# Two transformer layers with routed experts: dense x buffers, another order of loads, eleven more zero products

### What is the reference?

```python
def reference(x, ctx_768, ...):
    x = x + _L0_xattn_ref(_layernorm(x), ctx, ctx, Wq, bq, Wk, bk, Wv, bv)   # one head, 32 keys
    x = x + _L0_ffn_ref(_layernorm(x), ...)       # gated cell, one step for each of the 2 batches
    x = x + _L1_xattn_ref(_layernorm(x), ctx, w_q, w_k, w_v, w_o, b_o)       # 16 heads of 64
    x = x + _L1_ffn_ref(_layernorm(x), w_gate, W1, b1, W2, b2)               # 8 experts, top 2, gelu
    return x

def _L0_ffn_ref(x, wf, uf, bf, ...):
    def step(c, xt):
        ft = sigmoid(xt @ wf.T + c @ uf.T + bf)
        it = sigmoid(xt @ wi.T + c @ ui.T + bi)
        gt = tanh(xt @ wc.T + c @ uc.T + bc)
        return ft * c + it * gt
    c_final = scan(step, c0, x)
    return tanh(x @ wo.T + c_final @ uo.T + bo)
```

### Which lines change?

x is loaded into a dense buffer `x0` (a view of space that is used later) instead of the strided rows of `rows`; the first addition reads `x0` and writes `x`. The result is written to the dense `xn` and stored from there. SyncE's queue now has both halves of x and `wk1` directly behind `setup0`; ScalarE's queue has both halves of `xT`, then `gate_T`. The loads of w1, w2 and b2 are issued after `wo1` has landed. Eleven more products of zeros are issued: two at the start, four before the first turn of the probabilities, one behind it, and four ahead of the turn of the normalized x. In the expert stage VectorE copies the first turned slot after two normalized slots instead of four.

```diff
-WARM_UP, WARM_KEYS, WARM_COPY = 8, 2, 6
+WARM_UP, WARM_KEYS, WARM_COPY, WARM_FIRST = 10, 2, 6, 4
...
+        x0 = hT0.rearrange("p b (t d) -> p b t d", d=D)
...
             sp.dma_start(setup0[:, :], i["setup0"]).then_inc(setup0_in, 16)
-            sp.dma_start(x[:, 0], x_v[0]).then_inc(x_in[0], 16)
-            sp.dma_start(xT[:, 1], i["xT"][:, 1]).then_inc(xT_in[1], 16)
-            sp.dma_start(gate_T[:, :, :], i["gate_T"]).then_inc(gate_in, 16)
+            for b in range(B):
+                sp.dma_start(x0[:, b], x_v[b]).then_inc(x_in[b], 16)
+            sp.dma_start(wk1, i["wk1"]).then_inc(wk1_in, 16)
             sp.dma_start(wv1, i["wv1"]).then_inc(wv1_in, 16)
...
             sp.dma_start(setup2[:, :], i["setup2"]).then_inc(setup2_in, 16)
+            sp.wait_ge(wo1_in, 16)
             sp.dma_start(w1[:, :, :], i["w1"]).then_inc(w1_in, 16)
...
-                sp.dma_start(out_v[b], x[:, b]).then_inc(out_done, 16)
+                sp.dma_start(out_v[b], xn[:, b]).then_inc(out_done, 16)
...
             act.dma_start(setup1[:, :], i["setup1"]).then_inc(setup1_in, 16)
-            act.dma_start(x[:, 1], x_v[1]).then_inc(x_in[1], 16)
-            act.dma_start(wk1, i["wk1"]).then_inc(wk1_in, 16)
+            act.dma_start(xT[:, 1], i["xT"][:, 1]).then_inc(xT_in[1], 16)
+            act.dma_start(gate_T[:, :, :], i["gate_T"]).then_inc(gate_in, 16)
             act.dma_start(bo1[:, :], i["bo1"].partition_broadcast(P)).then_inc(bo1_in, 16)
...
-            def stay_busy(n):
+            def stay_busy(n, at=1):
                 for _ in range(n):
-                    mm(bank(1), zeros[:, 0:P], zeros[:, :])
+                    mm(bank(at), zeros[:, 0:P], zeros[:, :])
...
             keys_values1(5, wk1, wk1_in, range(0, 4))
+            stay_busy(WARM_FIRST)
             turn_probs0(0)
+            stay_busy(WARM_FIRST // 4)
             attend0(0)
...
+            stay_busy(WARM_FIRST, 3)
             pe.wait_ge(xn_ready, 1)
             turn_x(xn, 0)
...
-            take_moments(0)
+            take_moments(0, x0)
...
-                v.tensor_tensor(x[:, b], by_tile(bank(b)), x[:, b], ALU.add).then_inc(added0, 1)
+                v.tensor_tensor(x[:, b], by_tile(bank(b)), x0[:, b], ALU.add).then_inc(added0, 1)
...
             dve.wait_ge(b2_in, 16)
-            for n in range(FIRST_ROWS):
+            normalize_slots(0)
+            normalize_slots(1)
+            take_xgT(0)
+            for n in range(2, FIRST_ROWS):
                 normalize_slots(n)
-            take_xgT(0)
...
-                    last = v.scalar_tensor_tensor(out=x[:, 0, t, :], in0=back[:, k, 0, D * t:D * t + D],
+                    last = v.scalar_tensor_tensor(out=(x, xn)[k][:, 0, t, :], in0=back[:, k, 0, D * t:D * t + D],
...
-                v.tensor_tensor(x[:, 1], by_tile(back[:, k, 1]), x[:, 1], ALU.add).then_inc((first_added, res_ready)[k], 1)
+                v.tensor_tensor((x, xn)[k][:, 1], by_tile(back[:, k, 1]), x[:, 1], ALU.add).then_inc(
+                    (first_added, res_ready)[k], 1)
```

More of the change, by code:

```diff
@@ L839, in done, with take_moments @@
                 dve.wait_ge(dve_step, steps[0])
-            def take_moments(b):
+            def take_moments(b, values):
                 for t in range(T):
-                    last = v.bn_stats(stats[:, b, t, :], x[:, b, t, :])
+                    last = v.bn_stats(stats[:, b, t, :], values[:, b, t, :])
                 done(last)
@@ L886, in _ @@
             dve.wait_ge(x_in[1], 16)
-            take_moments(1)
+            take_moments(1, x0)
             def shift0(b):
@@ L926, in _ @@
             dve.wait_ge(added0, 1)
-            take_moments(0)
+            take_moments(0, x)
             add0(1)
@@ L930, in _ @@
             dve.wait_ge(added0, 2)
-            take_moments(1)
+            take_moments(1, x)
             normalize(1, 1)
```

### Where does the old version spend its time?

The page is one execution under the profiler, slowest core; times in us unless marked ns, Lnnn a source line. Parts: engine busy times, 40 slices in busy tenths (PEclk is TensorE's granted clock), DMA queues, the critical chain, the costliest instruction groups (busy, mean ns, idle before and its releaser), DMA issues.

```text
span 169.9 us, 2873 instructions
## 1 busy us (share of the span) xinstructions
PE 131.6 (77%) x803; PEld 104.5 (62%) x803; DVE 88.0 (52%) x297; ACT 64.8 (38%) x182; POOL 75.0 (44%) x86
## 2 busy tenths in 40 slices
PE   7975999899999998896746928868397799997000
PEld 2764779364587667683316828857396799996000
DVE  6828516622379999968644105552240556642052
ACT  1102004454436644689321125231522545564050
POOL 0303023100021873859677735737476556556200
PEclk9996557699999999999695795999959789999955
DMA  5999996000000000022022220201212120010154
GB/s 145 307 268 379 425 428 243 0 0 0 0 0 0 4 0 2 0 67 64 0 55 55 49 47 19 59 16 47 46 29 46 25 41 30 31 36 0 38 211 123
DMA packets 8223, 14.17 MB, mean 83 GB/s; under 512 B 1230, under 2 KB 5710, under 8 KB 7952
## 3 DMA queue, kind: packets, MB, share of 16 engines
q1 hardware_dynamic: 5376, 9.81, 16.8%
q0 software_dynamic: 1472, 2.59, 7.0%
q10 hardware_dynamic: 1360, 1.60, 3.2%
HBM read 11.88 MB, written 2.56 MB: 85 GB/s over the span
## 4 chain that ended last, share of the span: by engine, by line
PE 49%; DVE 13%; DMA 12%; POOL 9%; issue 6%; another core or an unknown queue 6%; DVEq 1%; ACTq 1%; ACT 1%; POOLq 0%
PE psum L532 45%; DMA wk<-in_wk 7%; PE psum L535 3%; POOL row_hot L333 3%; DMA late<-returned 2%; POOL xg L349 2%; POOL probs L321 2%; DVE small L966 2%; DMA xg<-table,fetch 2%; DVE rows L1181 1%; DMA returned<-y_out,dest 1%; DVE xgT L1149 1%; DVEq L1134 1%; DVE shifted L973 1%
## 5 line engine op out<-in xcount | busy, mean ns | idle before, releaser
L513 ACT ACTIVATE hT<-psum,setup 128x128 f32<-128x128 f32 x92 | 26.3, 369 | 43.1 <-PE psum L532 32.3
L532 PE MATMUL psum<-xgT,w_now 128*128 128x128 f32 x184 | 29.2, 310 | 9.4 <-DVE xgT L1149 9.4
L357 POOL DMA_INDIRECT returned<-y_out,dest x23 | 24.4, 1060 | 21.6 <-DVE y_out L1153 17.6
L532 PEld LDWEIGHTS psum<-xgT,w_now 128*128 128x128 f32 x184 | 26.3, 220 | 10.8 <-DVE xgT L1149 10.8
L532 PE MATMUL psum<-w,hT 128*128 x184 | 27.6, 300 | 4.8 <-ACT hT L513 3.7
L532 PEld LDWEIGHTS psum<-w,hT 128*128 128x128 f32 x184 | 25.5, 213 | 5.6 <-issue 5.5
L349 POOL DMA_INDIRECT xg<-table,fetch x23 | 22.5, 979 | 7.9 <-issue 6.7
L1153 DVE TENSOR_TENSOR y_out<-psum,b 128x128 f32<-128x128 f32 x23 | 6.7, 291 | 34.4 <-PE psum L532 24.3
L300 POOL TENSOR_SCALAR var_eps<-rows 128x4 f32<-128x4 f32 x7 | 1.8, 257 | 41.7 <-DVE rows L846 41.7
L532 PE MATMUL psum<-zeros 128*128 128x512 f16 x42 | 13.7, 482 | 1.2 <-DVE zeros L863 1.2
L1137 DVE COPY w_now<-w 128x512 f32 x23 | 10.1, 438 | 4.8 <-issue 2.8
(11 more groups left out here) (154 smaller groups left out, 209.3 us busy)
## 6 DMA issues: line engine op xcount, KB each, us to landing
w<-in_w SPq DMA_DIRECT2D x2, 2048.0 KB, 14.4
table<-rows SPq DMA_DIRECT2D x2, 260.0 KB, 3.7
gate_T<-in_gate_T SPq DMA_DIRECT2D x1, 512.0 KB, 9.0
wq<-in_wq SPq DMA_DIRECT2D x1, 512.0 KB, 10.9
wo1T<-in_wo1T SPq DMA_DIRECT2D x1, 512.0 KB, 11.6
wo<-in_wo SPq DMA_DIRECT2D x1, 512.0 KB, 12.7
b<-in_b SPq DMA_DIRECT2D x1, 512.0 KB, 17.1
late<-returned SPq DMA_DIRECT2D x2, 256.0 KB, 3.8
```

The source lines that it names most:

```text
L357: pool.indirect_dma_start(out=returned, out_offset=bass.IndirectOffsetOnAxis(ap=dest[:, n:n + 1], axis=0), in_=y_out[:, n, :], in_offset=N ...
L513: nc.scalar.activation(hT[:, n % 3, c, :], bank((5, 7)[n % 2])[:, P * c:P * c + P], ACT.Gelu, bias=b1[:, bass.ds(which, 1), c]).then_inc(g ...
L532: return nc.tensor.matmul(o, lhsT, rhs, start=start, stop=stop, skip_group_check=True)
```

### What were the times without the change?

| | |
|---|---|
| median of 3 runs | 171.82 us (171.37 to 174.75) |
| profiled execution | 171.81 us, its span 169.9 us |
| mean granted TensorE clock | 0.863 |
| busy share: PE, DVE, ACT, POOL | 77%, 52%, 38%, 44% |
| chain that ended last, by engine | PE 49%, DVE 13%, DMA 12%, POOL 9%, issue 6% |
| largest DMA piece of that chain | wk<-in_wk, from 2.34 us, 12.06 us long |

### What did the forecast say?

The start was taken as bound by loads, then by TensorE, mostly at half clock; with the clock up, VectorE's chain limits. Terms 3 + 4 + 2 - 2 + 1.3 = 8.3 us gave 163.5 us, range 158.0 to 169.0.

### Faster or slower?

The edit saved 2.8% of the run time.

The changed kernel takes 166.3 us (164.66 to 167.13, 10 runs) against 171.62 us before: a ratio of 0.9724, interval 0.968 to 0.9768, so 2.8% faster. Executions of one kernel fall into faster and slower ones, and the ratio compares only the faster ones, so it lies a little above the 0.969 of the two medians. The traced execution took 165.13 us, near the fastest; its span is 163.3 us, and its mean granted clock is 0.898 against 0.863.

The account below looks back on a forecast made before the run.

Parts of the forecast that it names:

- The start 3 us sooner: First attention: x second and third on its queue, wk1 landing near 10 us, so it starts about 3 us sooner.
- 4 us of gain by the clock: TensorE's two stretches, 13 us of work: if the clock stays at 1.00 for a good part, VectorE's chain limits; 4 us.
- 2 us of cost of the nine zeros: Chain around the first attention: zeros cost 0.22 to 0.45 us each, 2 to 4 us, about half in waits; 2 lost.
- The gate products at full clock, 2 us: Six gate products behind the first attention, 4.54 us before: full clock would save another 2 us.
- The experts, 1.3 us: Expert stage: first product could start near 88.4 instead of 90.76; the next still waits for VectorE, so 1.3 us gained.
- The dense store and the end: End of the kernel: dense stores there are worth little; no size given.
- the way to the other side: Clock stays at 0.50 despite early wk1, zeros eat the 3 us, experts' gain is lost in a later wait: 172.8 us.
- the feared 4 us of cost: In the way to the other side: the nine zeros cost their full 4 us on a TensorE without gaps.

### Why was the prediction right in direction, and which of its steps were off?

**What decided it.** The forecast was 8.3 us faster, 163.5 us, within 158 to 169; measured was 166.3 us against 171.62. The main cause is the nine zero products around the first attention, together with the earlier loads. With the zeros TensorE's granted clock is back at 1.00 from about 17.4 us on. Without them the otherwise changed kernel took 174.13 us (172.72 to 175.38), with them and the old expert order 169.08 us (167.88 to 170.31); without them the clock was 0.50 from 13 to 36.8 us, and the second attention came 7.42 us later. The zeros alone in the kernel before, with its late loads, brought the second attention from 50.49 to 47.20 us; with the earlier loads it came at 44.69. Which of the nine lift or hold the clock is open: in one trace without the first four it came back at 18.4 us and fell again at 25.3.

**The start 3 us sooner: too high, 1.95 us measured without the cost of the zeros.** The forecast let the first attention start 3 us sooner, because x and wk1 land earlier. The loads came as forecast: wk1 landed at 10.0 us (issued at 2.09, landed 7.9 later), and the scores were taken up at 10.48 instead of 12.98. But the key products, for which wk1 is needed, began at 13.16 instead of 14.45, only 1.29 us sooner. The step left out gate_T: TensorE's program has products with gate_T ahead of the key products, and ahead of these TensorE had stood already before the change, 0.85 us until 11.59. Now gate_T, moved to the other queue, landed at about 12.2 us, and TensorE stood 0.99 us until 12.28. Then four zeros at the slow clock held up the first turn of the probabilities by 1.71 us, though its input was ready at 13.05; it came at 15.96 instead of 16.20. So the start gained 0.24 + 1.71 = 1.95 us without the zeros' cost. With that cost almost nothing is left: in three more traces with the same start the turn came at 16.46 to 17.20. The Trainium skill, "Trainium Kernel Development and Optimization", section "Key Constraints", says that loads issued from different engines run on the same 16 DMA engines and interleave. The trace agrees in so far as the other queue gained gate_T nothing: its 512 KB took 10.1 us to land on ScalarE's queue, against 9.0 us on SyncE's before.

**The clock and the zeros: about right in size, off in the way.** Forecast were 4 us of gain by the clock and 2 us of cost of the nine zeros. From the first turn to the gate products it took 14.62 us before and 10.76 after, 3.86 us less. In these 10.76 us the four zeros ahead of the turn of the normalized x cost 0.86 us (24.57 to 25.43, with the input of that turn ready at 23.37); the one zero behind the first turn fell into a wait, since the value product came 0.78 us behind that turn with it and 0.79 us without it. So the clock gave 3.86 + 0.86 = 4.72 us, and the zeros cost 1.71 + 0.86 = 2.57 us: one of the nine fell into a wait, and not half of their time.

The way was another. The forecast let the gap ahead of the key products close and the clock stay at 1.00. The gap shrank, to 0.99 us, but the clock fell to 0.50 at 13.9 us all the same and came back at 17.3 us, behind five of the zeros. With early loads and without the nine zeros, TensorE stood 0.82 us at about 12 us and 0.37 us at about 15 us, then worked without a gap up to 30 us, and the clock did not come back in that time. The early loads by themselves moved the second attention to 52.11 us, 1.62 us later than in the kernel before; with the zeros there, they were worth 2.51 us. So the two parts are no sum: in these traces the early start paid only with the clock up. The forecast also read TensorE of the kernel before as busy without a gap from 14.45 us on; it stood 0.37 us ahead of 16.99.

The Trainium skill, "TensorE: Matmul & The Clock Gate", section "What's actually happening", says that the throttled state is the default and activity releases it. The traces agree in part: with the nine zeros the clock went from 0.50 to 1.00 between 14 and 18 us, but without them it stayed at 0.50 from 17 to 30 us with TensorE busy all the time.

**The gate products at full clock, 2 us: near, 1.70 us measured.** Six took 2.84 us instead of 4.54. The measured terms, 1.95 + 4.72 - 2.57 + 1.70, are the whole 5.80 us by which the second attention starts sooner (50.49 to 44.69). In the sum the start fell short by 1.05 us and the experts by 1.3; the rest nearly cancels.

**The experts, 1.3 us: none of it seen.** The forecast let the experts gain because their first product can start sooner. It did start sooner, 4.71 us behind the first fetch instead of 7.37. But ScalarE and VectorE were then held, VectorE until its first sum, 18.60 us behind the first fetch against 18.69 before. From the first fetch to the last result but one it took 72.90 against 72.92 us. With the old order put back the first sum came at 18.88 us; that kernel took 169.08 us, but its trace was already 1.1 to 1.3 us later ahead of the experts, so the times don't tell whether the order is worth something behind that sum. With 9 instead of 13 fetches in a row the first sum came at 13.15 us, 1.7 us after the issue of the last of them ended. So the hold moves with the run of fetches, and up to that sum the earlier product gained nothing. What holds the engines is not shown: the profile names only a remote releaser. Even that shortening gave no time, since a later hold of 6.69 us took its place (167.78 us, against 167.0 with 13 fetches).

**The rest.** The dense store and the end were worth 0.5 us in this pair of traces, which the forecast had called little; over all eight traces the end takes 13.42 and 13.59 us with the old store and 13.0 to 13.3 with the new one. Of the way to the other side, the clock that stays at 0.50 in spite of early loads is what the kernel did without the nine zeros. Of the feared 4 us of cost 2.57 were there, but the clock gave back more.

### What carries over to other kernels?

A load that comes sooner helps only as far as the next instruction in program order needs nothing that comes later: list for each queue what was pushed back, not only what was moved up. A stretch of TensorE at half clock is a cost of its own; look at the granted clock by stretch, and test products of zeros with and without the other change, because the two may pay only together. Ahead of counting a gain in a later stage, look for a wait there that an earlier input does not shorten.

### What did the runs show of the hardware?

- Work without a gap did not by itself bring TensorE's clock back. Without the nine zeros TensorE was busy all the time from 17 to 30 us with small products and attention products, at a granted clock of 0.50 throughout. In the kernel before, with the same products and no zeros among them, it was 0.50 from 14.0 to 27.6 us, 1.00 until 31.1 and 0.50 until 34.5. With nine products of zeros among the work and the early loads, four traces have 1.00 from 18 us on, through the gate products.
- In the run of GpSimd's indirect fetches ScalarE and VectorE came to a stop though the products that they read were done. In the changed kernel VectorE stood from 86.68 to 95.91 us and ScalarE from 88.35 to 96.01, while TensorE had ended the products for them by 89.0 and 89.9. In seven traces with 13 fetches in a row VectorE's first sum came 18.6 to 18.9 us behind the first fetch, with 9 fetches 13.15 us; that is 1.7 to 2.6 us after the issue of the last fetch of the row ended. The cause is open.
